# Stacked query and key parts: blocks of sixteen neighbouring partitions, or rows seven apart

## The chip, the cores and the metric

The kernel runs on the 8 cores of one Trainium2 chip, one batch element of 512 tokens by 256 features on each core, with no traffic between the cores. The metric is the device time of the slowest core, in microseconds. Each core has a tensor engine (PE), a vector engine (DVE), a scalar engine (ACT), GpSimd (POOL) and SyncE (SP), which here only issues DMAs, and 16 DMA engines.

## The reference

Four residual blocks on x of shape (8, 512, 256), each gated by a tanh: cross-attention with a context, a transformer block (self-attention and a mixture of 8 experts with the 2 best chosen), cross-attention again, and a mixture of 8 low-rank experts. So there are three attention layers, 0 and 2 with the context as keys and values, 1 with x itself.

```python
x = x + tanh(g_xattn[0]) * L0_xattn(layernorm(x), ctx, ctx, mask, ...)   # attention layer 0
x = x + tanh(g_ffn[0])   * L0_ffn(layernorm(x), ...)                     # attention layer 1, then experts
x = x + tanh(g_xattn[1]) * L1_xattn(layernorm(x), ctx, ctx, ...)         # attention layer 2
x = x + tanh(g_ffn[1])   * L1_ffn(layernorm(x), ...)                     # low-rank experts

# an attention layer, 16 heads of 16 features
scores = einsum('bnlh,bnph->bnlp', q, k) / sqrt(16)
attn   = softmax(scores, axis=-1)
out    = einsum('bnlp,bnph->bnlh', attn, v)
```

All is in float32.

## The kernel before

**Split numbers.** TensorE multiplies in a reduced float32 form (F32R). Each factor is therefore kept as two parts, high and low, whose sum is the full number, and a product is made of three: high by high, and each high by the other's low. For the attention scores the contraction runs over only 16 features of a head, so the three products are stacked along the partitions: `q_stack` holds the parts (high, high, low) of a head's query (`Q_ORDER`), `k_stack` the parts (high, low, high) of its key (`K_ORDER`), and one matmul over 126 partitions sums all three.

**The stacks.** Both have 128 partitions by 16 heads by 512 tokens. Part r (0, 1 or 2) is 16 partitions, one for each feature of a head. In the kernel before, it is the block 16r to 16r + 15. Two more rows, `FILL_ROW` and the next (48 and 49), carry the mask as a fill value, with ones against them, and rows 126 and 127 (`MAX_ROW`) carry the row maximum of the scores for the second pass. All other rows are zero in one of the stacks. GpSimd writes constants into the whole stacks ahead of layers 0 and 2 (L484 and the memset after the experts).

**How the parts come there.** The projections leave the features of four heads in 64 neighbouring partitions of `qk_part`. One DMA (`load_stack`, L380) takes such a group of 64 partitions by 512 tokens, 128 KB, and lays it down as 16 partitions by 4 heads by 512 tokens: 64 runs of 2 KB. A head group (four heads) needs three transfers for q and three for k, a layer has four groups, so a layer has 24. All are issued by SyncE, in the order of the groups, but for two of group 0 in layers 0 and 1 (`STACKED_BY_POOL`, `stack_again`, L502), which GpSimd issues.

**The two passes.** An attention layer runs over 64 units (16 heads, 4 tiles of queries). At step i TensorE makes the scores of unit i (L726) and the vector engine takes their maximum (L1190). After a group of 16 units the maxima are split into two parts, transposed by TensorE (L653), copied by the scalar engine (L942) and put into rows 126 and 127 of `q_stack` by a DMA of 16 KB, `load_max` (L402). In SyncE's order `load_max` of group 0 stands behind all stack transfers of the layer. The second pass, 24 steps behind (`LAG`), makes the scores transposed with the maximum already taken off (L742), the scalar engine takes the exponential (L992), and L796 weighs the values. The first L742 of a layer waits for `load_max` of group 0; the first L726 waits for the six stack transfers of group 0. Small matmuls on the identity (`keep_clock`, L758) fill TensorE in steps 13 to 23.

Between layers 1 and 2 the experts use the memory of the stacks for their weights and intermediates; those are written by the compute engines over all partitions.

Of the kernel before, what the change touches and what calls it, by code (L numbers as in the profile page):

```python
# [11 lines left out]
F32 = mybir.dt.float32  # L12
# [8 lines left out]
P = 128  # L21
CORES, S, D = 8, 512, 256
H, HD = 16, 16
NT, NC = S // P, D // P
GH = 4
# [14 lines left out]
DATA_HIGH_FIRST = ((0, 0), (1, 0), (0, 1))  # L40


FILL_ROW, MAX_ROW = 3 * HD, P - 2
Q_ORDER, K_ORDER = (0, 0, 1), (0, 1, 0)
FILL_AT = 64

# [128 lines left out]
def build(nc, ins, out_d):  # L175
# [10 lines left out]
    def x_act_of(task):  # L186
        return act_reads[x_index[task] + 1]

    def x_dve_of(task):
        return dve_reads[x_index[task] + 1]  # L190
# [170 lines left out]
    def _(sp):  # L361
# [5 lines left out]
        def load_stack(layer, op, g):  # L367

            dst, order = ((q_stack, Q_ORDER), (k_stack, K_ORDER))[op]
            c, rows = g // (CH // GH), slice(GROUP * (g % (CH // GH)), GROUP * (g % (CH // GH)) + GROUP)  # L370
            task = (layer, "QK"[op], c)
            masked = op == 1 and layer == 0
            for part in range(2):
                if part == 0:
                    sp.wait_ge(*((k0_high, c + 1) if masked else (x_act, x_act_of(task))))
                else:
                    sp.wait_ge(*((k0_low, c + 1) if masked else (x_dve, x_dve_of(task))))
                for r in range(len(order)):
                    if order[r] == part and (layer, op, g, r) not in STACKED_BY_POOL:
                        sp.dma_start(dst[HD * r:HD * r + HD, GH * g:GH * g + GH, :].bitcast(F32),  # L380
                                     qk_part[rows, op, part, c, :].bitcast(F32)).then_inc(stack_loaded[g], 16)

        def load_fill(c, which):
# [39 lines left out]
        for layer in range(LAYERS):  # L423
            if layer == 0:
# [6 lines left out]
                for g in range(2):  # L431
                    load_stack(0, 1, g)
                    load_stack(0, 0, g)
# [4 lines left out]
                for g in range(2, NG):  # L438
                    load_stack(0, 1, g)
                    load_stack(0, 0, g)  # L440
# [39 lines left out]
    def _(pool):  # L480
# [14 lines left out]
        def stack_again(layer, op):  # L495

            dst, at = ((q_stack, 1), (k_stack, 2))[op]
            if (layer, op) == (0, 1):
                pool.wait_ge(k0_high, 1)
            else:  # L500
                pool.wait_ge(x_act, x_act_of((layer, "QK"[op], 0)))
            pool.dma_start(dst[HD * at:HD * at + HD, 0:GH, :].bitcast(F32),  # L502
                           qk_part[0:GROUP, op, 0, 0, :].bitcast(F32)).then_inc(again_loaded[layer][op], 16)

        pool.wait_ge(w_low, 3)
        for op in (1, 0):
            stack_again(0, op)
# [43 lines left out]
        for t in range(NT):  # L551
            pool.tensor_scalar(h_res[:, t, :], x_res[:, t, :], mean_var[:, t, 0:1], small[:, 2, t:t + 1],  # L552
                               ALU.subtract, ALU.mult).then_inc(kept, 1)
            if t == 1:
                for op in range(2):
                    stack_again(1, op)
# [834 lines left out]
```

## Time and profile before

| | |
|---|---|
| time, median of 3 runs | 479.65 us (479.58 to 479.91) |
| profiled execution, span of the slowest core | 466.6 us |
| the profiled execution's own time | not listed apart; the median less the span is 13.05 us |
| spans of the 8 cores | 463.9 to 466.6 us |
| TensorE matmul busy | 421.8 us, 90% of the span |
| vector engine busy | 301.6 us, 65% |
| scalar engine busy | 195.4 us, 42% |
| DMA queue of SyncE (q1) | 28.42 MB, 29.0% of 16 engines' span |

The span runs from the first to the last instruction of a core. Busy shares are averages over stages that differ, so a small share says nothing on what one stage waits for. "Idle before" is the time in which an engine stood still ahead of an instruction, and the name behind it is what released it. The DMA share is the summed time of the packets over the time of 16 engines; overlap of packets can bring it above 1. The granted clock is a share of TensorE's full speed: 1.00 is 2.4 GHz and 0.50 is 1.2 GHz.

### The profile page before, as it was taken

To read this page: it belongs to the slowest core of one execution; us is meant where nothing else is said; L and a number is where in the kernel's file an instruction comes from. 1 tells how busy PE (TensorE), PEld (TensorE's weight loads), DVE (VectorE), ACT (ScalarE), POOL (GpSimd) and SP (SyncE) were. 2 spreads that over 40 slices of the span, in tenths; PEclk is the share of its full clock that TensorE was granted. 3 is DMA by queue.
4 is the path that set the end of the run, shared out by engine and by line. 5 is a ranking of instruction groups with operands and counts; after the bars stand their busy time and mean duration, and the time that the engine had idled before them with its cause. 6 is when DMAs were issued, how large, how long until landed. Compare 5 with 4: busy or idle time off the path is not lost.

```text
span 466.6 us, 6155 instructions; the slowest of 8 cores (463.9 to 466.6 us)
## 1 busy us (share of the span) xinstructions
PE 421.8 (90%) x2274; PEld 305.2 (65%) x2274; DVE 301.6 (65%) x577; ACT 195.4 (42%) x358; POOL 136.9 (29%) x103
## 2 busy tenths in 40 slices
PE   5488599999866999999899999999989699999996
PEld 5375465546655645477688888888879375553766
DVE  6936778723557787145867777777767499871445
ACT  1330067774300776845533234223212117678242
POOL 6653540000500400043445456455246500000002
PEclk9687979999979899999899999999999769999998
DMA  7249920000399100061023123210201990000001
GB/s 192 98 71 121 175 117 0 2 3 7 53 121 132 38 1 2 3 194 78 17 119 135 42 94 136 94 44 1 90 1 49 121 109 1 3 0 4 0 2 45
DMA packets 11140, 29.34 MB, mean 63 GB/s; under 512 B 1670, under 2 KB 3462, under 8 KB 10086
## 3 DMA queue, kind: packets, MB, share of 16 engines
q1 hardware_dynamic: 10918, 28.42, 29.0%
q0 software_dynamic: 192, 0.52, 0.8%
q8 instruction: 18, 0.29, 0.3%
q14 instruction: 12, 0.10, 0.1%
HBM read 18.52 MB, written 0.52 MB: 41 GB/s over the span
## 4 chain that ended last, share of the span: by engine, by line
PE 77%; DVE 9%; DMA 8%; issue 2%; ACT 2%; SPq 0%; POOL 0%; DVEq 0%
PE ps L815 17%; PE ps L726 12%; PE ps L742 11%; PE ps L832 10%; PE ps L796 10%; PE ps L758 4%; DMA q_stack<-gates_t 4%; DMA q_stack<-qk_part 3%; DVE neg_max L1190 2%; PE ps L631 2%; DMA k_stack<-qk_part 1%; PE ps L618 1%; PE ps L660 1%; PE ps L780 1%; PE ps L868 1%
## 5 line engine op out<-in xcount | busy, mean ns | idle before, releaser
L1190 DVE TENSOR_REDUCE neg_max<-ps 128x1 f32<-128x512 f32 x192 | 120.1, 682 | 39.0 <-PE ps L726 38.5
L992 ACT ACTIVATE probs<-ps 128x512 f32<-128x512 f32 x192 | 101.4, 599 | 49.4 <-PE ps L742 48.5
L726 PE MATMUL ps<-k_stack,q_stack 126*128 126x512 f32 x192 | 91.4, 504 | 13.8 <-DMA q_stack<-qk_part 7.7
L742 PE MATMUL ps<-q_stack,k_stack 128*128 128x512 f32 x192 | 75.9, 431 | 9.0 <-DMA q_stack<-gates_t 9.0
L726 PEld LDWEIGHTS ps<-k_stack,q_stack 126*128 126x128 f32 x192 | 41.3, 217 | 49.8 <-DVE neg_max L1190 26.0
L742 PEld LDWEIGHTS ps<-q_stack,k_stack 128*128 128x128 f32 x192 | 36.6, 197 | 31.7 <-ACT probs L992 15.8
L1019 ACT ACTIVATE o_t<-ps 128x512 f32<-128x512 f32 x32 | 19.1, 597 | 84.0 <-PE ps L815 84.0
L796 PE MATMUL ps<-probs,v_aug 128*32 128x512 f32 x384 | 51.1, 605 | 0.6 <-ACT probs L992 0.6
L815 PE MATMUL ps<-x_part,k_stack 128*128 128x512 f32 x192 | 47.2, 395 | 0.0
L815 PE MATMUL ps<-x_part,q_stack 128*128 128x512 f32 x192 | 46.6, 392 | 0.0
L758 PE MATMUL ps<-consts 128*128 128x128 f32 x254 | 39.6, 297 | 5.0 <-DMA consts<-in_consts 5.0
L758 PEld LDWEIGHTS ps<-consts 128*128 128x128 f32 x254 | 39.0, 213 | 6.9 <-DMA consts<-in_consts 5.0
L815 PEld LDWEIGHTS ps<-x_part,k_stack 128*128 128x128 f32 x192 | 35.7, 192 | 6.8
L815 PEld LDWEIGHTS ps<-x_part,q_stack 128*128 128x128 f32 x192 | 35.1, 188 | 7.2 <-ACT x_part L928 0.2
L832 PE MATMUL ps<-q_stack 128*128 128x256 f32 x128 | 26.5, 290 | 2.3 <-DVE q_stack L1261 2.3
L593 POOL TENSOR_TENSOR k_stack<-probs,q_stack 128x512 fp32r<-128x512 f32 x2 | 3.0, 1516 | 84.3 <-ACT q_stack L1036 84.3
L832 PE MATMUL ps<-k_stack,qk_part 128*128 128x256 f32 x192 | 25.2, 283 | 1.3 <-POOL qk_part L574 1.3
L832 PEld LDWEIGHTS ps<-k_stack,qk_part 128*128 128x128 f32 x192 | 24.7, 191 | 2.4 <-POOL qk_part L574 1.5
L832 PEld LDWEIGHTS ps<-q_stack 128*128 128x128 f32 x128 | 21.7, 197 | 3.3 <-issue 2.7
L563 POOL TENSOR_TENSOR q_stack<-raw,q_stack 128x512 fp32r<-128x512 f32 x6 | 8.4, 1430 | 42.8 <-ACT q_stack L968 42.8
L552 POOL TENSOR_SCALAR h_res<-x_res,mean_var,small 128x256 f32<-128x256 f32 x4 | 4.8, 1214 | 53.7 <-DVE x_norm L1078 53.6
L1275 DVE TENSOR_TENSOR o_raw<-o_t,ps 128x512 f32<-128x512 f32 x16 | 11.0, 687 | 14.8 <-PE ps L815 14.8
(170 smaller groups left out, 586.1 us busy)
## 6 DMA issues: line engine op xcount, KB each, us to landing
probs<-in_exp_w SPq DMA_DIRECT2D x5, 1536.0 KB, 7.5
raw<-in_exp_w SPq DMA_DIRECT2D x3, 1536.0 KB, 8.2
k_stack<-qk_part SPq DMA_DIRECT2D x34, 128.0 KB, 7.9
q_stack<-qk_part SPq DMA_DIRECT2D x34, 128.0 KB, 8.6
w_raw<-in_att_w SPq DMA_DIRECT2D x9, 256.0 KB, 7.5
raw<-in_lora_w SPq DMA_DIRECT2D x2, 512.0 KB, 3.9
wo<-in_att_w SPq DMA_DIRECT2D x3, 256.0 KB, 8.0
x_res<-in_x SPq DMA_DIRECT2D x1, 512.0 KB, 7.0
```

What stands on the lines that cost most here:

```text
L563: pool.tensor_tensor(e_part[n % 2][1][:, block_cols(i)], raw[n % 3][:, block_cols(i)], e_part[n % 2][0][:, block_cols(i)].bitcast(F32), AL ...
L631: last = pe.matmul(out, w_part[wp][:, m, c, tile(i)], data[ap][:, c, :], start=n == 0, stop=n == 5)
L726: pe.matmul(ps[:, M_BANKS[i % len(M_BANKS)], :], q_stack[0:MAX_ROW, h, t * P:t * P + P], k_stack[0:MAX_ROW, h, :], start=True, stop=True). ...
L742: pe.matmul(ps[:, E_BANK[e], :], k_stack[:, GH * g + j, kt * P:kt * P + P], q_stack[:, GH * g + j, :], start=True, stop=True).then_inc(kq_ ...
L758: pe.matmul(ps[:, PV_BANKS[0], 0:P], ident, ident, start=True, stop=True)
L796: last = pe.matmul(ps[VW * j:VW * j + VW, PV_BANKS[g], :], v_aug[:, kt, GH * g + j, :], probs[:, at % 3, j, :], start=kt == 0, stop=kt == ...
L815: last = pe.matmul(dst[:, f % 2, :], part(e, wp, which)[:, c * FF + f * P:c * FF + f * P + P], x_part[ap][:, c, :], start=k == 0, stop=k == 5)
L832: last = pe.matmul(ps_y[:, t % 2, 0:D], hid_part[e % 2][ap][:, f, t * P:t * P + P], part(e, wp, 2)[:, f * D:f * D + D], start=k == 0, stop ...
L992: act.activation(probs[:, at % 3, e % GH, :], ps[:, E_BANK[e], :], ACT.Exp, scale=SCALE).then_inc(exped, 1)
L1019: act.activation(silu[:, f % 2, :], ps_g[:, f % 2, :], ACT.Silu).then_inc(silu_made, 1)
L1190: dve.tensor_reduce(neg_max[:, n // 16 % 2, t, j:j + 1], ps[:, M_BANKS[i % len(M_BANKS)], :], AX.X, ALU.max, negate=True).then_inc(maxed, 1)
L1275: dve.tensor_tensor(hid[f % 2][:, :], silu[:, f % 2, :], ps_u[:, f % 2, :], ALU.mult)
```

## The change

Part r of a stack no longer lies in the 16 neighbouring partitions from 16r on, but in the partitions r, r + 7, r + 14 and so on to r + 105 (`ROW_STEP`). The three parts lie interleaved over partitions 0 to 107, and the two rows of the fill and the ones move to partitions 3 and 4, which no part uses. Both stacks are laid out alike, so each product of a q row and a k row stays the same; only their order along the contraction changes. The source of each transfer, its size, who issues it and in which order stay as they were, and no instruction is added or moved on any engine.

```diff
--- before.py
+++ after.py
@@ -40,7 +40,8 @@
 DATA_HIGH_FIRST = ((0, 0), (1, 0), (0, 1))
 
 
-FILL_ROW, MAX_ROW = 3 * HD, P - 2
+FILL_ROW, MAX_ROW = 3, P - 2
+ROW_STEP = 7
 Q_ORDER, K_ORDER = (0, 0, 1), (0, 1, 0)
 FILL_AT = 64
 
@@ -377,7 +378,7 @@
                     sp.wait_ge(*((k0_low, c + 1) if masked else (x_dve, x_dve_of(task))))
                 for r in range(len(order)):
                     if order[r] == part and (layer, op, g, r) not in STACKED_BY_POOL:
-                        sp.dma_start(dst[HD * r:HD * r + HD, GH * g:GH * g + GH, :].bitcast(F32),
+                        sp.dma_start(dst[r:r + ROW_STEP * (HD - 1) + 1:ROW_STEP, GH * g:GH * g + GH, :].bitcast(F32),
                                      qk_part[rows, op, part, c, :].bitcast(F32)).then_inc(stack_loaded[g], 16)
 
         def load_fill(c, which):
@@ -499,7 +500,7 @@
                 pool.wait_ge(k0_high, 1)
             else:
                 pool.wait_ge(x_act, x_act_of((layer, "QK"[op], 0)))
-            pool.dma_start(dst[HD * at:HD * at + HD, 0:GH, :].bitcast(F32),
+            pool.dma_start(dst[at:at + ROW_STEP * (HD - 1) + 1:ROW_STEP, 0:GH, :].bitcast(F32),
                            qk_part[0:GROUP, op, 0, 0, :].bitcast(F32)).then_inc(again_loaded[layer][op], 16)
 
         pool.wait_ge(w_low, 3)
```

## Rows read from the trace of the kernel before

**Rows 1.** The page: its first line

```profile
span 466.6 us, 6155 instructions; the slowest of 8 cores (463.9 to 466.6 us)
```

**Rows 2.** The page: the chain that ended last, by line

```profile
PE ps L815 17%; PE ps L726 12%; PE ps L742 11%; PE ps L832 10%; PE ps L796 10%; PE ps L758 4%; DMA q_stack<-gates_t 4%; DMA q_stack<-qk_part 3%; DVE neg_max L1190 2%; PE ps L631 2%; DMA k_stack<-qk_part 1%; PE ps L618 1%; PE ps L660 1%; PE ps L780 1%; PE ps L868 1%
```

**Rows 3.** The chain of waits in time (start us, us, what), layers 0, 1, 2

```profile
30.11 6.76 DMA q_stack<-qk_part
...
51.24 7.47 DMA q_stack<-gates_t
...
125.00 6.81 DMA k_stack<-qk_part
...
144.98 6.54 DMA q_stack<-gates_t
...
364.01 5.05 DMA q_stack<-qk_part
...
382.86 2.41 DMA q_stack<-gates_t
```

**Rows 4.** Timeline of TensorE (start us, us, what [idle before <-releaser])

```profile
36.91 4.16 PE L726 MATMUL ps<-k_stack,q_stack 126*128 126x512 f32 x7 [3.31 <-DMA q_stack<-qk_part]
...
58.75 0.80 PE L742 MATMUL ps<-q_stack,k_stack 128*128 128x512 f32 x1 [4.77 <-DMA q_stack<-gates_t]
...
131.86 1.65 PE L726 MATMUL ps<-k_stack,q_stack 126*128 126x512 f32 x3 [5.60 <-DMA k_stack<-qk_part]
...
151.57 0.50 PE L742 MATMUL ps<-q_stack,k_stack 128*128 128x512 f32 x1 [3.90 <-DMA q_stack<-gates_t]
...
369.10 8.41 PE L726 MATMUL ps<-k_stack,q_stack 126*128 126x512 f32 x14 [4.40 <-DMA q_stack<-qk_part]
...
385.32 0.50 PE L742 MATMUL ps<-q_stack,k_stack 128*128 128x512 f32 x1 [0.39 <-DMA q_stack<-gates_t]
```

**Rows 5.** Timeline of SyncE, layer 0's stack transfers

```profile
28.11 1.32 SPq L380 DMA_DIRECT2D k_stack<-qk_part  x2
...
43.44 1.88 SPq L380 DMA_DIRECT2D q_stack<-qk_part  x3
```

**Rows 6.** DMA view: 131 to 145 us, 357.8 to 358.2, 69.7 to 70.2

```profile
DMA packets 1028, 1.69 MB, mean 121 GB/s; under 512 B 207, under 2 KB 207, under 8 KB 1027
...
q1 hardware_dynamic: 1027, 1.68, 108.6%
...
DMA packets 49, 0.08 MB, mean 190 GB/s; under 512 B 12, under 2 KB 12, under 8 KB 49
...
q1 hardware_dynamic: 49, 0.08, 54.4%
...
DMA packets 10, 0.02 MB, mean 33 GB/s; under 512 B 2, under 2 KB 2, under 8 KB 10
...
q1 hardware_dynamic: 10, 0.02, 8.6%
```

**Rows 7.** Line L380, window 122.9 to 123: one issue and its landing

```profile
L380 SPq DMA_DIRECT2D q_stack<-qk_part x1: 596/596/596, 122.8 to 122.8; - x1
...
DMA to landing us min/median/max: 3.4/3.4/3.4
```

**Rows 8.** The page: reductions of the scores on the vector engine

```profile
L1190 DVE TENSOR_REDUCE neg_max<-ps 128x1 f32<-128x512 f32 x192 | 120.1, 682 | 39.0 <-PE ps L726 38.5
```

**Rows 9.** Windows: us, busy PE PEld DVE ACT POOL, clock, DMA share, GB/s

```profile
57.00:63.60 6.60, 4.85 (x11) 3.81 (x12) 2.94 (x5) 2.99 (x5) 4.18 (x5) 0.50 0.72 283
385.30:392.00 6.70, 6.68 (x30) 3.77 (x31) 6.54 (x13) 5.03 (x10) 0.00 (x0) 1.00 0.00 0
```

**Rows 10.** Line L742 in windows 58:110, 150:200, 385:440: first and last start

```profile
L742 PE MATMUL ps<-q_stack,k_stack x64: 389/398/796, 58.8 to 105.9; 128*128 128x512 f32 x64
...
L742 PE MATMUL ps<-q_stack,k_stack x64: 389/398/793, 151.6 to 198.0; 128*128 128x512 f32 x64
...
L742 PE MATMUL ps<-q_stack,k_stack x64: 389/398/793, 385.3 to 430.7; 128*128 128x512 f32 x64
```

## The prediction

> **What bounds the kernel now.** I read the page first, then the chain of waits in order of time, then TensorE's timeline around each DMA that the chain names, and last the DMA packets themselves. The span is 466.6 us [rows 1]. The median of the timed runs is 479.65 us; the profiled execution has no time of its own shown, so what lies around its span is taken as 479.65 - 466.6 = 13.05 us, which this change does not touch. A time below is the span's sum plus 13.05.
>
> The page's chain by line shows TensorE nearly everywhere, but also three DMA entries: q_stack<-gates_t 4%, q_stack<-qk_part 3%, k_stack<-qk_part 1% [rows 2]. In order of time these are six pieces, two at the head of each of the three attention layers [rows 3]. The first of a pair is the last stack transfer of head group 0: issue to landing 6.76, 6.81 and 5.05 us. The second is load_max of group 0, 16 KB: 7.47, 6.54 and 2.41 us. The reader should see that the same 16 KB take 2.41 us in layer 2 and three times that in layer 0: nothing in the transfer differs, so the rest is a queue in front of it.
>
> TensorE stands still for these pieces: 3.31 and 4.77 us in layer 0, 5.60 and 3.90 in layer 1, 4.40 and 0.39 in layer 2 [rows 4], 22.4 us in all. This is the whole stake, apart from the clock.
>
> Why is there a queue? SyncE issues stack transfers at 1.88 us for three, 0.63 each [rows 5]. In the stretch 131 to 145 us of core 0 the queue q1 moves 1.68 MB with its engines booked at 108.6% of 16: always full, at 121 GB/s [rows 6]. A 128 KB transfer is then served in 131/121 = 1.08 us. Work comes each 0.63 us and leaves each 1.08 us, so 24 transfers of a layer pile up some 24 x 0.45 = 11 us of backlog. The first of a layer, which finds nothing ahead, lands after 3.4 us [rows 7]: 1.1 us of service and 2.3 us that no service time changes.
>
> **The change part by part.**
>
> Nothing is added, removed or reordered on any engine. Each stack transfer keeps its source (64 neighbouring partitions), its bytes and its 64 runs of 2 KB; only the 16 destination partitions move, from 16 neighbours to every seventh one of 0 to 107. The two constant rows move from 48 and 49 to 3 and 4, in transfers of two target rows as before, which land long before anything waits for them; cost nothing. The matmuls still contract 126 or 128 partitions, so their time (L726, L742) cannot move.
>
> What is the service time of a stack transfer when the target rows are spread? No row shows it, so it is bounded. From below: the 2 KB packets. In the full queue 1027 records share 1.086 x 16 x 14 us = 243 us, and 207 of them are small ones: 243/820 = 297 ns for a 2 KB packet if the small ones take nothing, 237 if all take alike; I say about 290. At the start of layer 2's first two stack transfers, before the queue fills, the same kind of packet takes 0.544 x 16 x 0.4 us / 37 = 94 ns, and for the gates_t transfer (SBUF to SBUF too, two neighbouring target rows) 0.086 x 16 x 0.5 us / 8 = 86 ns [rows 6]. So engines and the reading of the 64 source rows manage 90 ns; they slow to 290 only after some packets are under way, as a crowd of 16 engines on a few neighbouring rows behind a short buffer would. Four packets an engine at 94 ns is S = 0.38 us. From above: nothing changes, S = 1.08. I take S = 0.5, near the fast end, since two of three rows stand there and reads are shown not to bind at first; anything under 0.63 empties the queue as fast as SyncE fills it.
>
> The Trainium skill, SBUF — State Buffer, section on Door 1 (the DMA port swizzle), says that bandwidth goes by how many of 16 ports the partitions reach, that rows 0 to 15 reach four of them and 0 to 63 only eight; its figure for 16 partitions is 104 GB/s, and the trace agrees with 121. By its port formula the rows 7 apart reach 14 ports with at most two engines on one. What in it speaks against a full gain is that the source is 64 partitions, eight ports, 196 to 218 GB/s: S would be 0.60 to 0.67 us, an estimate from that page. With S = 0.6 the sum below would come to 460.2 us.
>
> *Layer 0.* Group 0 needs six transfers (four by SyncE, two by GpSimd), issued from 28.11, the last at 30.11. With S = 0.5 the last lands at max(30.11 + S, 28.11 + 6S) + 2.3 = 33.4 (before: 30.11 + 6.76 = 36.87). TensorE is busy until 36.91 - 3.31 = 33.60, so the scores start there: 3.3 us gained, all of that idle time. Then what is late next is the other chain. The scores' stage is set by the vector engine's reductions (682 ns each [rows 8]) and shifts as a whole. TensorE reaches its first transposed score (L742) at 58.75 - 4.77 = 53.98, shifted to 50.7. load_max is issued at 51.24 - 3.3 = 47.9 (SyncE has finished its stack issues at 43.44 + 1.88 = 45.3, so it is free) and lands 2.41 later, with no queue: 50.35. So L742 starts at 50.7 in place of 58.75: 8.05 us gained in the layer.
>
> *Layer 1.* Issues from 122.8 (the transfer of [rows 7]) to 125.00. Landing max(125.5, 122.8 + 3.0) + 2.3 = 128.1, before 131.81: 3.7 gained; TensorE has been idle since 126.3, so some 1.9 us of wait stay. First L742: by its own pace 151.57 - 3.90 = 147.67, shifted to 144.0; by load_max 144.98 - 3.7 + 2.41 = 143.7. It starts at 144.0: 7.6 us gained.
>
> *Layer 2.* The three transfers of q for group 0 wait for q itself; the last goes out at 364.01 and lands at 364.01 + 0.5 + 2.3 = 366.8, before 369.06: 2.25 gained. First L742: pace 384.93 - 2.25 = 382.7; load_max 382.86 - 2.25 + 2.41 = 383.0. It starts there: 2.25 gained in the layer, since load_max hardly queued here.
>
> Sum 8.05 + 7.6 + 2.25 = 17.9 us.
>
> *The clock.* After the idle 4.77 us the granted clock is 0.50 (1.2 GHz) from 57.0 to 63.6; in layer 2, with 0.39 us of idle before L742, it is 1.00 (2.4 GHz) from 385.3 on [rows 9]. The 64 L742 of a layer start over 58.8 to 105.9 = 47.1, 151.6 to 198.0 = 46.4 and 385.3 to 430.7 = 45.4 us [rows 10]. The work is the same, so the cold stretch costs 1.7 us in layer 0 and 1.0 in layer 1, and both idle times that come ahead of it are gone above. I count the 2.7. The cold stretch at the scores' start falls where DVE paces; I count it nothing, though it may give up to 1 us.
>
> Total 17.9 + 2.7 = 20.6: 479.65 - 20.6 = 459.05, say 459.0 us. The low end: S at 0.38 gives layer 1 the bound max(125.38, 125.08) + 2.3 = 127.7, 0.5 more, layer 2 0.1 more, and up to 2 x 1 us from the clock at the scores' start: 456.4; I take 455.5. Around the three heads nothing else waits for these DMAs: the mixture of experts between layers 1 and 2 reads no stack transfer and simply comes earlier.
>
> **The rivals.**
>
> *Reads take over halfway.* Sixteen engines read 64 neighbouring rows, and the 94 ns were seen for 0.4 us only. Take S = 0.85 us. Layer 0: landing 28.11 + 5.1 + 2.3 = 35.5, 1.4 gained; L742 by pace at 53.98 - 1.4 = 52.6; the queue drains at 28.11 + 24 x 0.85 + 2.3 = 50.8, so it does not hold load_max: 6.15 gained. Layer 1: 130.2, 1.6 gained, L742 at 146.1, 5.5 gained. Layer 2: 364.01 + 0.85 + 2.3 = 367.2, 1.85. Sum 13.5, and half the clock's 2.7: 464.8 us. The point to see: even S = 0.85 wins most of the second waits.
>
> *Nothing opens up.* The 290 ns might be what 16 engines take from SBUF to SBUF wherever the rows lie; gates_t, fast on two neighbouring rows, speaks for it in that nearness alone is not slow. Against it are the 94 ns with 16 engines. Then the time is 479.65 us, no change.
>
> *Slower: the issue becomes the queue.* SyncE's 0.63 us an issue is for neighbouring target rows; if stepped rows cost its descriptor work twice, 1.28 us, then load_max, which stands behind all stack issues in SyncE's order, goes out late. Layer 0: 24 issues from 28.11 end at 58.8, + 2.41 = 61.2 in place of 58.75, +2.5. Layer 1: 22 issues from 122.8, 151.0 + 2.41 = 153.4 in place of 151.57, +1.9. Layer 2: 18 issues from 364.01 - 2 x 0.63 = 362.75 end at 385.8, + 2.41 = 388.2 in place of 385.32, +2.9. Time 479.65 + 7.3 = 486.9. It decides from about 1.2 us an issue (28.11 + 24x + 2.41 = 58.75). Against it: count and size of the runs stay the same.
>
> **How the numbers follow.** Forecast (S under 0.65) 0.76; reads halfway 0.14; nothing opens up 0.06; slower 0.04. The likeliest gives 459.0. The range 455.5 to 466 takes in both ends of S down to the halfway case, and leaves out some 0.15. About 0.2% (1 us) is what a measurement of this kernel can tell from no change. Faster 0.90, same 0.06, slower 0.04.
>
> **What would show it.** Right: packets of 2 KB in the stack stretches near 90 to 150 ns, the DMA share there under 0.7 in place of 1.09, landings of the last stack transfers of a layer after about 3 us; no TensorE idle ahead of the first L742 of layers 0 and 1 beyond 0.5 us; about 2 us of idle left ahead of the first L726 of layers 1 and 2; clock 1.00 behind the first L742. Wrong: packets still near 290 ns (nothing opens), or SyncE issues well over 0.63 us (the slower case), or the waits gone but the 64 L742 of layer 0 still spread over 47 us (the clock term).

## The result, and the profile after

The changed kernel took 461.8 us against 479.62 us, a ratio of 0.9624 (95% interval 0.9605 to 0.9643): 3.8% faster. Measured again on another chip beside the kernel before, it took 447.25 us against 468.4, a ratio of 0.9555 (0.9540 to 0.9571): 21.2 us faster. The forecast was 459.0 us, 20.6 us faster.

The two pairs differ because of the clock, and the numbers can't be read without this: in the first comparison the cores of the changed kernel ran some 160 us of attention layers 0 and 1 at a granted clock of 0.81. The profile of the kernel before has no such stretch. That its times of 479.65 us had one is inferred: wherever a run lists both, the time is 1.8 to 1.95 us more than the span of the slowest core, so 479.65 us belongs to a span near 478, and in the last set of runs the cores of the kernel before with a mean clock near 0.89 span 474 to 479 us, those near 0.95 span 462 to 467.

The page of the first profile of the changed kernel: its first line, the clock in 40 slices, SyncE's queue, and the chain by line. Below it, in a second fence, a row of the windows view of the same run, core 0 (us; busy PE, PEld, DVE, ACT, POOL; clock; DMA share; GB/s).

```profile
span 460.3 us, 6155 instructions; the slowest of 8 cores (456.2 to 460.3 us)
...
PEclk9778888888878888899999999999999879999998
...
q1 hardware_dynamic: 10918, 28.42, 19.3%
...
PE ps L816 18%; PE ps L727 12%; PE ps L743 11%; PE ps L797 11%; PE ps L833 10%; PE ps L759 5%; DVE neg_max L1191 2%; PE ps L632 2%; DMA q_stack<-qk_part 1%; PE ps L661 1%; PE ps L781 1%; PE ps L654 1%; PE ps L619 1%; PE ps L642 1%; PE ps L772 1%
```

```profile
60.00:80.00 20.00, 20.00 (x96) 10.82 (x93) 14.00 (x25) 12.35 (x23) 0.00 (x0) 0.81 0.01 2
```

Against [rows 1, 2] the reader should see three things. Of the three DMA entries of the chain only one is left, q_stack<-qk_part with 1% in place of 3%. The queue q1 moves the same 28.42 MB in 19.3% of 16 engines' span, where the table of before had 29.0%: the same bytes cost the engines a third less. And the clock has digits of 8 (one is a 7) from slice 4 to slice 17; 0.81 in the row below, with TensorE busy for all 20 us there.

For this reason the steps are read from the second profile of the changed kernel, which ran without such a stretch, on its slowest core. First the pieces of DMA in its chain, then TensorE's timeline at the heads of the layers, then SyncE's timeline and the landing of the last stack transfer of layer 0, under it the landing of the same transfer in the kernel before (issued at 44.7 us), then the DMA view of 118 to 126 us.

```profile
29.41 4.18 DMA q_stack<-qk_part
...
113.92 3.77 DMA k_stack<-qk_part
...
345.15 2.66 DMA q_stack<-qk_part
...
361.35 2.25 DMA q_stack<-gates_t
```

```profile
33.63 0.96 PE L727 MATMUL ps<-k_stack,q_stack 126*128 126x512 f32 x3 [0.73 <-DMA q_stack<-qk_part]
...
117.74 1.65 PE L727 MATMUL ps<-k_stack,q_stack 126*128 126x512 f32 x3 [2.56 <-DMA k_stack<-qk_part]
...
347.85 0.96 PE L727 MATMUL ps<-k_stack,q_stack 126*128 126x512 f32 x3 [1.99 <-DMA q_stack<-qk_part]
...
363.64 0.50 PE L743 MATMUL ps<-q_stack,k_stack 128*128 128x512 f32 x1 [0.23 <-DMA q_stack<-gates_t]
```

```profile
42.74 1.88 SPq L381 DMA_DIRECT2D q_stack<-qk_part  x3
46.34 0.67 SPq L403 DMA_DIRECT2D q_stack<-gates_t  x1
...
DMA to landing us min/median/max: 2.6/2.6/2.6
...
DMA to landing us min/median/max: 13.4/13.4/13.4
```

```profile
DMA packets 1000, 1.65 MB, mean 206 GB/s; under 512 B 198, under 2 KB 198, under 8 KB 999
...
q1 hardware_dynamic: 999, 1.64, 72.6%
```

The six pieces of [rows 3] are four: load_max has gone from the chain in layers 0 and 1. The last stack transfer of group 0 lands after 4.18, 3.77 and 2.66 us in place of 6.76, 6.81 and 5.05. The idle time of [rows 4] is 0.73, 2.56 and 1.99 us ahead of the first scores, and 0.23 us ahead of the first transposed ones in layer 2; layers 0 and 1 have none there. SyncE issues three transfers in 1.88 us as in [rows 5], but the last of layer 0 lands after 2.6 us in place of 13.4: the backlog of 11 us is gone. The queue stands at 72.6% with 206 GB/s; [rows 6] had 108.6% with 121. A 2 KB packet takes at most 0.726 x 16 x 8 us / 801 = 116 ns (801 are the 999 packets less the 198 small ones), against 297 by the same sum.

The stages in TensorE's timeline, median over the cores, in us. The stages "to" end with the start of the named matmul, the second passes with the end of their last one:

| stage | before | after, second profile | gain | forecast |
|---|---|---|---|---|
| start to first L726 (L727 after), layer 0 | 36.3 | 33.3 | 3.0 | 3.3 |
| to first L742 (L743), layer 0 | 21.7 | 15.3 | 6.4 | 4.75 |
| the 64 of the second pass, layer 0 | 47.3 | 46.4 | 0.9 | 1.7 |
| to first L726, layer 1 | 25.6 | 22.6 | 3.0 | 3.7 |
| to first L742, layer 1 | 19.6 | 14.7 | 4.9 | 3.9 |
| second pass, layer 1 | 46.8 | 46.5 | 0.3 | 1.0 |
| to first L726, layer 2 (with the experts) | 170.7 | 168.2 | 2.5 | 2.25 |
| to first L742, layer 2 | 16.1 | 15.5 | 0.6 | 0 |
| second pass and the rest | 81.3 | 81.5 | -0.2 | 0 |
| span | 465.3 | 444.0 | 21.3 | 20.6 |

### The profile page after: what moved, and what is told of

It is laid out like the page before. It is cut to its first block, busy times and chain, and to the rows that moved or that the text cites. A ratio compares the mean times of both kernels' runs of the same rounds, so it can differ in the third digit from the quotient of the medians.

```text
span 460.3 us, 6155 instructions; the slowest of 8 cores (456.2 to 460.3 us)
## 1 busy us (share of the span) xinstructions
PE 433.5 (94%) x2274; PEld 310.6 (67%) x2274; DVE 302.0 (66%) x577; ACT 198.3 (43%) x358; POOL 136.9 (30%) x103
## 3 DMA queue, kind: packets, MB, share of 16 engines
q1 hardware_dynamic: 10918, 28.42, 19.3%
## 4 chain that ended last, share of the span: by engine, by line
PE 83%; DVE 9%; DMA 4%; issue 2%; ACT 2%; SPq 0%; POOL 0%; DVEq 0%
PE ps L816 18%; PE ps L727 12%; PE ps L743 11%; PE ps L797 11%; PE ps L833 10%; PE ps L759 5%; DVE neg_max L1191 2%; PE ps L632 2%; DMA q_stack<-qk_part 1%; PE ps L661 1%; PE ps L781 1%; PE ps L654 1%; PE ps L619 1%; PE ps L642 1%; PE ps L772 1%
## 5 line engine op out<-in xcount | busy, mean ns | idle before, releaser
L993 ACT ACTIVATE probs<-ps 128x512 f32<-128x512 f32 x192 | 103.9, 599 | 46.5 <-PE ps L743 45.4
L727 PE MATMUL ps<-k_stack,q_stack 126*128 126x512 f32 x192 | 92.7, 508 | 5.3 <-DMA q_stack<-qk_part 2.3
L743 PE MATMUL ps<-q_stack,k_stack 128*128 128x512 f32 x192 | 78.1, 443 | 0.2 <-DMA q_stack<-gates_t 0.2
L727 PEld LDWEIGHTS ps<-k_stack,q_stack 126*128 126x128 f32 x192 | 41.1, 216 | 45.6 <-DVE neg_max L1191 32.3
L797 PE MATMUL ps<-probs,v_aug 128*32 128x512 f32 x384 | 56.7, 667 | 0.4 <-ACT probs L993 0.4
L743 PEld LDWEIGHTS ps<-q_stack,k_stack 128*128 128x128 f32 x192 | 38.8, 209 | 23.4 <-ACT probs L993 18.0
L759 PE MATMUL ps<-consts 128*128 128x128 f32 x254 | 41.8, 309 | 4.9 <-DMA consts<-in_consts 4.9
L759 PEld LDWEIGHTS ps<-consts 128*128 128x128 f32 x254 | 41.5, 225 | 6.8 <-DMA consts<-in_consts 4.9
L594 POOL TENSOR_TENSOR k_stack<-probs,q_stack 128x512 fp32r<-128x512 f32 x2 | 3.0, 1524 | 81.3 <-ACT q_stack L1037 81.3
L797 PEld LDWEIGHTS ps<-probs,v_aug 128*32 128x32 f32 x384 | 7.8, 111 | 19.7 <-ACT probs L993 14.6
```

The costliest lines, as they stand in the source:

```text
L727: pe.matmul(ps[:, M_BANKS[i % len(M_BANKS)], :], q_stack[0:MAX_ROW, h, t * P:t * P + P], k_stack[0:MAX_ROW, h, :], start=True, stop=True). ...
L743: pe.matmul(ps[:, E_BANK[e], :], k_stack[:, GH * g + j, kt * P:kt * P + P], q_stack[:, GH * g + j, :], start=True, stop=True).then_inc(kq_ ...
L759: pe.matmul(ps[:, PV_BANKS[0], 0:P], ident, ident, start=True, stop=True)
L797: last = pe.matmul(ps[VW * j:VW * j + VW, PV_BANKS[g], :], v_aug[:, kt, GH * g + j, :], probs[:, at % 3, j, :], start=kt == 0, stop=kt == ...
L993: act.activation(probs[:, at % 3, e % GH, :], ps[:, E_BANK[e], :], ACT.Exp, scale=SCALE).then_inc(exped, 1)
```

## The experiments

In e1 to e7 and in the second measurement of the changed kernel the times of either kernel are those without the clock of 0.81, and the ratios are from these. In e8 to e11 some cores of nearly every execution had it, the kernel before among them (479.92 us), so these four have no ratio and e8, e9 and e10 are read from the cores that ran without it. The expectations of e1 to e4 are reckoned from 479.65 us, where the kernel before took 468.15 us beside them: compare what each gains, not the times.

**Which target rows make a transfer slow (e1, e4, e10).** Three kernels change the partitions of a part and nothing else.

```diff
 # e1: rows three apart, FILL_ROW 48       e10: rows four apart, FILL_ROW 64
+    return slice(r, r + 3 * (HD - 1) + 1, 3)
+    return slice(r, r + 4 * (HD - 1) + 1, 4)
 # e4: blocks of sixteen at 0, 32 and 64, FILL_ROW 48
+    return slice(32 * r, 32 * r + HD)
```

Rows three apart:

> Rows three apart (part r in r, r+3 ... r+45) with the two constant rows at 48 and 49: the same 48 rows filled as in the blocks, but interleaved. Theory A (the waits come from too few target rows' ports, and the low clock of 0.81 from about 30 us on comes from the faster burst of stack transfers): at most three of sixteen target rows share a port in place of four, so 2 KB packets of the stack transfers fall from about 290 ns to between 150 and 225, service 0.6 to 0.9 us a transfer, the first scores of layers 0 and 1 still 1.5 to 3 us earlier; the clock of 0.81 appears or not with the burst; 463 to 470 us. Rival B (the low clock comes from where the rows lie in the matmul's contraction): the same rows are filled as before, so the clock stays at 1.00 outside of the idle stretches and the time is 453 to 458 us. Rival C (denser work of TensorE at the heads of the layers brings the low clock): low clock as in the kernel with rows seven apart, 463 to 466 us.

Blocks of neighbours at other places:

> Blocks of sixteen neighbours at rows 0, 32 and 64 in place of 0, 16 and 32, so each transfer still goes to sixteen neighbouring rows. Theory A (neighbouring rows share few ports): packets stay at 240 to 300 ns, waits as before, no low clock, 476 to 480 us (a little may come from the third part, which lies on other ports than the first two). Rival B (row placement in the contraction sets the clock): the low clock of 0.81 appears with the old waits, 485 to 490 us. Rival D (it is a matter of which rows are used, not of nearness): packets fall under 150 ns and the time under 470 us.

Rows four apart:

> Rows four apart (part r in r, r+4 ... r+60, constants at 64 and 65): two target rows in each group that shares a port, over half of the partitions, where rows seven apart have one or two over nearly all. If the count of engines on one port sets the packet (290 ns for four, 225 for three in the kernel with rows three apart), a 2 KB packet takes 150 ns at most in a full queue, a transfer 0.6 us, just under SyncE's 0.63: no backlog, and the time is that of rows seven apart within 1 us, 447 to 448.5 us, with group 0 landing 0.3 to 0.6 us later. If the spread over all partitions counts, it lies between three apart and seven apart, 449 to 450 us.

e1 took 452.12 us against 468.15, a ratio of 0.9649 (0.9621 to 0.9677): 16.0 us faster, less than the 21.2 of rows seven apart. e4 took 467.64 against 468.15, 0.9990 (0.9977 to 1.0003): no change. e10 took 459.93 against 479.92 with the low clock on other cores; its undisturbed cores have a median span of 444.8 us, where rows seven apart have 444.0. The DMA view of each in a stretch full of stack transfers, e1 first (36 to 48 us), then e4 (129 to 143), then e10 (core 4, 118 to 126), and under it TensorE's first scores of layer 1 in e10:

```profile
DMA packets 1071, 1.76 MB, mean 147 GB/s; under 512 B 210, under 2 KB 210, under 8 KB 1071
...
q1 hardware_dynamic: 1071, 1.76, 108.9%
```

```profile
DMA packets 1023, 1.68 MB, mean 120 GB/s; under 512 B 207, under 2 KB 207, under 8 KB 1022
...
q1 hardware_dynamic: 1022, 1.67, 108.7%
```

```profile
DMA packets 1004, 1.66 MB, mean 208 GB/s; under 512 B 203, under 2 KB 203, under 8 KB 1002
...
q1 hardware_dynamic: 1002, 1.64, 70.7%
...
116.73 0.98 PE L732 MATMUL ps<-k_stack,q_stack 126*128 126x512 f32 x3 [2.87 <-DMA k_stack<-qk_part]
```

By the sum used above a 2 KB packet takes 1.089 x 16 x 12/861 = 243 ns in e1, 1.087 x 16 x 14/815 = 299 in e4, and 0.707 x 16 x 8/799 = 113 in e10, where the kernel before had 297 and the changed one 116. In e1 and e4 the queue is full, in the other two it isn't, so there SyncE's issue sets the rate and the 113 and 116 ns are what the packets take at that rate. e1's 243 ns lies outside the 150 to 225 that its expectation had.

The order is that of how many of the sixteen target rows share a group of four partitions, counted with the group 32 further up: four in the blocks wherever they lie, three at most in rows three apart, two at most in rows four and seven apart. Without the group 32 further up the count is four, two, one and one, in the same order; that e1's packet is 0.82 of the blocks' speaks for three of four, but no run parts the two counts. Rows four apart lie in half of the partitions and do as well as rows seven apart over nearly all. So at this rate of issue it is the crowd on one group that counts and not the spread. e1 fills the same 48 rows as the kernel before and is 16 us faster, e4 fills others and is not: which rows of the contraction hold numbers has no weight.

The grouping is that of the Trainium skill, SBUF — State Buffer, section on Door 1: partition bits 2 to 4 and 6 choose the port. With four target rows on a port the blocks' packets give 4 x 2048/297 ns = 28 GB/s a port, where the page has 27. But the page lets the bandwidth go by how many ports are reached, and its figure for eight is 189 to 218 GB/s. By its formula rows three apart and rows four apart reach eight each, and the trace has 147 GB/s in a full queue for the first and 208 in one that isn't full for the second. Here the fullest port decides, not the number of them.

e1 also tests the sum of the rival "Reads take over halfway", though its service is slow for another cause. It is 131/147 = 0.89 us a transfer where the rival took 0.85, and the gain is 16.0 us where the rival had 13.5 and half of 2.7: at half the remedy most of the second waits are gone, as that sum said.

**Does the low clock belong to the change (e2, e3, the kernel again).**

```diff
 # e2: layer == 2 (FILL_ROW 48)            e3: layer < 2 (FILL_ROW 3)
+    return slice(r, r + 7 * (HD - 1) + 1, 7) if layer == 2 else slice(HD * r, HD * r + HD)
+    return slice(r, r + 7 * (HD - 1) + 1, 7) if layer < 2 else slice(HD * r, HD * r + HD)
```

Layer 2 alone:

> Rows seven apart in attention layer 2 alone; layers 0 and 1 in blocks of sixteen. Theory A: layer 2's share of the gain alone, 2.3 us, and up to 1 us from the clock: 476.5 to 477.5 us; layers 0 and 1 as before with the clock at 1.00 or 0.50, mean clock about 0.94. If row placement alone (B) brought the low clock, layer 2 would show 0.81 too and the time would be 479 to 482 us.

Layers 0 and 1 alone:

> Rows seven apart in attention layers 0 and 1, blocks in layer 2. Theory A and C: the low clock of 0.81 from about 30 to 192 us as in the changed kernel, mean clock about 0.90, and only layer 2's 2.3 to 3 us missing: 463.5 to 464.8 us. If the low clock were chance, it would be missing here and the time would be about 454 us.

The changed kernel again:

> The changed kernel, unchanged, on another chip. If the low clock of 0.81 between 30 and 192 us that its first profile shows belongs to the kernel, it comes again and the time is 461 to 462 us. If it belongs to that chip or that hour, and rows seven apart in layers 0 and 1 alone (449.8 us against 468.15) tell the truth, the clock is 1.00 outside of the idle stretches and the time is 468.15 less 18.4 less 4.4, that is 445 to 447 us.

e2 took 463.74 against 468.15 (0.9904, 0.9885 to 0.9923), 4.4 us less where 2.3 and up to 1 from the clock were expected; e3 took 449.78 (0.9602, 0.9579 to 0.9626), 18.4 us less; the changed kernel 447.25 against 468.4. None of the three profiles shows 0.81, and theories A and C, that the faster burst of transfers or the denser work at the heads of the layers brings it, fell. The parts add up to 22.8 against 21.2 us measured together on another chip, which the three intervals (0.9, 1.1 and 0.7 us) just allow. That the stretch comes to the old layout too is shown by one execution of e8, which has the blocks of before. The rows are core 0 and core 4 of that execution in the same 20 us:

```profile
60.00:80.00 20.00, 20.00 (x95) 10.70 (x94) 15.81 (x30) 13.42 (x26) 3.52 (x4) 0.81 0.02 9
...
60.00:80.00 20.00, 20.00 (x106) 10.10 (x108) 18.13 (x33) 15.02 (x30) 4.17 (x5) 1.00 0.07 25
```

Same program, same moment, clock 0.81 and 1.00. With the blocks, rival B (the rows' place in the contraction) falls too. What sets the clock isn't settled here; it is not the change.

**What the wait for load_max waits for (e5, e9).** Both keep the blocks, and so the slow transfers.

```diff
 # e5: SyncE issues load_max of group 0 ahead of the stacks of groups 2 and 3
+                load_max(0, 0)
                 sp.wait_ge(k_set, 2)
 # e9: the scalar engine issues it on its own queue, SyncE does not
+            if (kind, i) == ("N", 0):
+                act.wait_ge(x_act, x_act_of((stage, "N", 0)))
+                act.dma_start(q_stack[MAX_ROW:MAX_ROW + 2, 0:GH, :].bitcast(F32),
+                              max_rows.bitcast(F32)).then_inc(max_loaded[0], 16)
```

> Blocks of sixteen as before, but SyncE issues load_max of group 0 after the stack transfers of groups 0 and 1 and ahead of those of groups 2 and 3. If the second wait of a layer is only the queue in front of load_max, it goes without any faster transfer: 4.8 us in layer 0, 3.9 in layer 1, 0.4 in layer 2, and 2.7 from the clock behind them, 456 to 458 us where the kernel before has 468. The first waits of 3.3, 5.6 and 4.4 us stay. Rival: the transfers of groups 2 and 3 now come late for step 32, and 2 to 5 us go there: 460 to 465 us.

> Blocks of sixteen with slow stack transfers as before, but the scalar engine issues load_max of group 0 on its own queue, right behind its copy, in place of SyncE. If the second wait is the queue of stack transfers in front of load_max on the same rings, it lands after some 3 us and the wait goes with every stack transfer as slow as before: 4.8, 3.9 and 0.4 us, and 3 us from the clock, 456 to 458 us; the first waits of 3.3, 5.6 and 4.4 us stay. That would put the rest of the 21 us, some 9 to 10, on the first waits. Rival: the 16 KB share the DMA engines with the full queue and land late all the same, 464 to 468 us.

e5 took 476.96 us against 468.4, a ratio of 1.0182 (1.0163 to 1.0201): slower by 8.6 us, outside both expectations. TensorE's timeline of layer 0 in e5, and SyncE's:

```profile
62.80 0.80 PE L730 MATMUL ps<-k_stack,q_stack 126*128 126x512 f32 x1 [4.94 <-DMA q_stack<-qk_part]
...
74.45 0.50 PE L746 MATMUL ps<-q_stack,k_stack 128*128 128x512 f32 x1 [3.05 <-DMA q_stack<-gates_t]
...
50.69 0.66 SPq L402 DMA_DIRECT2D q_stack<-gates_t  x1
...
52.76 2.38 SPq L380 DMA_DIRECT2D k_stack<-qk_part  x3
```

The first transposed scores come 5.0 us earlier (16.7 us behind the first scores in place of 21.7), as expected, so the wait is indeed the queue. But SyncE now sits at load_max until 50.69 and only then issues groups 2 and 3. TensorE waits 4.94 us for group 2 and 3.05 for the load_max of group 1, which has got into the same queue, and the second pass of layer 0 takes 55.7 us in place of 47.3; those of layers 1 and 2 are longer too. The wait is not taken away, only moved, and the time from 37 to 50 us, in which the transfers of groups 2 and 3 went before, is lost to them. This order did not mend it; the faster transfer does.

e9 took 482.99 where the kernel before had 479.92 in that set. On the cores without the low clock the first transposed scores of layer 0 come 1.0 us later than in the kernel before (22.7 in place of 21.7), those of layer 1 2.0 later. Core 4, the chain's piece of load_max, the DMA view of 50.5 to 57.5 us with its rate in 40 slices of 0.175 us, and the queues q1 and q10 (the scalar engine's) in that of 57.6 to 58.3:

```profile
50.41 8.90 DMA q_stack<-gates_t
...
GB/s 105 187 176 35 164 152 47 176 176 82 117 176 94 117 176 94 105 176 94 176 105 152 94 129 140 222 340 223 351 351 246 269 340 328 351 492 737 129 421 609
DMA packets 718, 1.51 MB, mean 216 GB/s; under 512 B 109, under 2 KB 109, under 8 KB 692
...
q1 hardware_dynamic: 718, 1.51, 109.0%
...
q1 hardware_dynamic: 33, 0.30, 116.0%
q10 hardware_dynamic: 10, 0.02, 6.5%
```

The 16 KB are issued at 50.41, and for 7 us no packet of q10 moves (the view has q1 alone); the first ones come at 57.6. So a second queue does not pass the backlog of the first: of the two expectations, the rival's mechanism won. The test has a flaw: with load_max gone from SyncE's order, the weights and the first expert (256 KB three times, 1.5 MB) are issued before it, from 44.6 us, and stand in front too. The rate tells the two apart. For 25 slices, to 54.9 us, it is that of the slow stack transfers, from there on two to three times that: so some 4 us of the 7 are the stacks' backlog, the rest are weights and the start of the expert. Nor is the order of issue kept to the end: while q10 moves its 16 KB, q1 moves 0.30 MB of the expert's 1.5 MB in the same 0.7 us.

**The clock's term (e6, e8).** Blocks as before, with small matmuls in the wait for load_max.

```diff
+                    if e == 0 and layer < 2:
+                        keep_clock((20, 16)[layer])     # e8; (36, 30) in e6
                     if e % 16 == 0:
                         pe.wait_ge(max_loaded[g], 16 * (layer + 1))
```

> Blocks of sixteen as before; 36 and 30 small matmuls on the identity stand in the wait for load_max of layers 0 and 1, so that TensorE works through the idle time, which itself stays. It measures the clock's term alone. By the prediction's own sum: the stretch at 0.50 behind the first L742 goes, 1.7 us in layer 0 and 1.0 in layer 1, 465 to 466 us against 468.15. Rival: the clock falls anyway, or falls at another place, and the time is the same.

e6 took 471.2 against 468.4, 1.0061 (1.0040 to 1.0082): slower. TensorE's timeline shows why:

```profile
52.46 8.20 PE L760 MATMUL ps<-consts 128*128 128x128 f32 x72
60.41 0.48 PE L744 MATMUL ps<-q_stack,k_stack 128*128 128x512 f32 x1
```

The 36 small matmuls (two entries each) last 8 us, 0.22 a piece, and run past the landing: the first transposed scores come 2.5 us later than in the kernel before in layer 0 and 3.2 later in layer 1. The second passes behind them are shorter, 45.6 and 45.7 us in place of 47.3 and 46.8, but the fill costs more. So with fewer of them:

> Blocks of sixteen, the wait for load_max of layers 0 and 1 filled with 20 and 16 small matmuls (0.22 us each by the run before, where 36 and 30 took 8.0 us and ran past the landing by about 3 us), so 4.4 and 3.5 us, inside the idle 4.8 and 3.9. The wait keeps its length and only the clock behind it changes: the 64 L742 of layer 0 start over 45.5 us in place of 47.1 and those of layer 1 over 45.4 in place of 46.4, so 465 to 466 us against 468.3. Rival: the fill brings nothing, since the clock falls elsewhere: 468.

e8 on core 4, first and last start of the 64 of the second pass in layers 0 and 1:

```profile
L744 PE MATMUL ps<-q_stack,k_stack x64: 389/397/793, 58.0 to 103.6; 128*128 128x512 f32 x64
...
L744 PE MATMUL ps<-q_stack,k_stack x64: 389/397/793, 149.3 to 194.9; 128*128 128x512 f32 x64
```

45.6 and 45.6 us, where [rows 10] has 47.1 and 46.4. e8 took 477.48 us against 479.92. The waits keep their length (21.7 and 19.6 us from the first scores to the first transposed ones, as before). So the clock of 0.50 behind the idle time costs 1.5 and 0.8 us (1.3 and 0.8 by the medians over the cores), against the 1.7 and 1.0 that the prediction took from the rows. The median span of the undisturbed cores is 462.0 us in place of 465.3. That is 1 us more than the two, and lies in the last stage, which the fill doesn't touch and which differs by 2 us from core to core.

**Filling what is left (e7, e11).** Rows seven apart, with small matmuls ahead of the first scores' wait in layers 1 and 2.

```diff
+                    if i == 0:
+                        keep_clock((0, 15, 15)[layer])   # e7; (0, 7, 7) in e11
                     if i % (GH * NT) == 0:
```

> Rows seven apart, and 15 small matmuls ahead of the wait for the first stack transfers in layers 1 and 2, where 1.9 us of idle time are left. If this rest of idle time still lets the clock fall at the heads of layers 1 and 2, the fill gives 0.5 to 2 us against the changed kernel of the same call; if the vector engine sets the pace there, nothing.

> Rows seven apart and 7 small matmuls (1.5 us) ahead of the wait of 1.9 us for the first stack transfers of layers 1 and 2. With 15 of them (3.3 us) the clock stayed at 1.00 at the head of layer 1 but the fill ran past the landing by 1.4 us, and the time was 446.8 against 447.25. If the clock stays up with 7 as well, the overrun is saved: 444.5 to 446 us. Otherwise 447.

e7 took 446.76 us, the changed kernel in the same set 447.25: 0.1% apart, which isn't to be told from nothing. The traces show a gain and a cost of the same size. In the changed kernel's second profile the clock falls to 0.50 for 3 to 4 us at the head of layer 1 on three of the eight cores, and these take 15.5 to 15.7 us from the first scores to the first transposed ones, the others 14.7. In e7 it falls on none, and all take 14.6. But the first scores of layer 1 start 0.6 us later (23.2 us behind the second pass in place of 22.6), as the fill runs past the landing. e11 took 461.05 in the set with the low clock, where the only neighbour is the kernel before at 479.92, and 461.05/479.92 = 0.961 is close to the 0.9624 of the changed kernel in the first comparison. Its expectation of 444.5 to 446 us could not be tested, since no execution ran without the low clock. In e11 the fill ends where the wait does:

```profile
125.38 2.04 PE L761 MATMUL ps<-consts 128*128 128x128 f32 x14
127.55 1.08 PE L729 MATMUL ps<-k_stack,q_stack 126*128 126x512 f32 x3
```

and the idle time of 1.9 us is down to 0.1, but the transfers land no earlier. Neither is a version that beats the changed kernel by a measured amount.

## Why the prediction was right, and where it was not

**The queue and its service.** Right. The forecast had full-queue packets of 290 ns fall to 90 to 150, the DMA share under 0.7, the last landing after 3 us: measured 116 ns, 0.73 (just over), 2.6 us. By the packets a transfer takes 4 x 116 ns = 0.46 us, near the S = 0.5 of the forecast. For the crowded start of a layer S was too low. There the last of the six transfers lands 6.2 us behind the first issue in layer 0 (27.41 to 33.59 on the slowest core) and 5.9 in layer 1, where the sum had 5.3 for both, as if S were 0.61 to 0.65. The engines are not full then: from 29 to 32 us SyncE's queue stands at 41.9% and GpSimd's at 37.1%, together 79%. What holds the transfers back isn't shown. So from the first issue to the first scores layer 0 gained 2.6 us (8.8 to 6.2) in place of 3.3; the other 0.4 of the table's 3.0 is that these cores issued earlier. The first stage of layer 1 gained 3.0 in place of 3.7, with 2.56 us of idle time left in place of 1.9.

**The second waits.** Right in place and near in size. Both are gone (4.77 and 3.90 us), load_max lands after 2.25 us in layer 2 where 2.41 was taken. e5 shows that they were the queue's.

**The clock.** The mechanism was right behind the first transposed scores, and a term at the scores' start was left at nothing; the two misses have opposite signs. Behind the first transposed scores I took 1.7 + 1.0 = 2.7 us; e8 has 1.5 + 0.8, and the changed kernel itself only 0.9 + 0.3 = 1.2. Its second passes take 46.4 and 46.5 us at full clock, where those of e8 take 46.0 and 45.9 on the same measure. The half microsecond arises within the first eight L743 of a pass (4.8 us in place of 4.3). A likely reason is that the wait had let the vector engine run ahead (in e8 it stands idle for 4.3 us at once there); that is argued and not tested.

At the scores' start I counted nothing, or up to 1 us a layer at the low end, on the ground that the vector engine paces there. It doesn't while the clock is 0.50. The kernel before has 0.50 from 36.9 to 43 us, the changed one 1.00 from 33.6 to 40.9, and the same four matmuls in that stretch, before and after, take

```profile
40.88 1.91 PE L649 MATMUL ps<-wo,consts 128*128 128x256 f32 x4
...
37.04 1.03 PE L650 MATMUL ps<-wo,consts 128*128 128x256 f32 x4
```

The stage of layer 0 gained 6.4 us, 1.6 more than its idle 4.8, and that of layer 1 gained 4.9 where 3.9 was idle, or 4.0 on the three cores where the clock still falls. By the medians the term that I left at nothing is 2.6 us, against 1.5 us too many behind the transposed scores.

**What lies around the span.** This step failed, and only by luck without harm. I took 479.65 - 466.6 = 13.05 us as time around the span that no change touches. It is 1.8 us, by every run that lists both; the other 11 are the stretch at clock 0.81, which the timed runs must have had and the profiled execution had not. So the span and the time that the sum joined came from different clocks. With the stretch in both kernels the difference came out smaller (17.8 us in place of 21.2) and still inside the range. Part of the reason stands in the traces: the stretch ends at 191 to 193 us in every trace that has it, whatever the kernel has reached by then. The second pass of layer 1 ends at 194 us in the changed kernel's first profile, nearly all of it inside, and is 5.7 us longer than at full clock. In e8's core 0, with the blocks, it ends at 207, and is 3.7 us longer than on the cores without the stretch. Being faster, the changed kernel has more of its work in the slow stretch. The forecast's sign "clock 1.00 behind the first L742" came true in the second profile alone. A gap of 13 us between span and time should have been a question and not a constant.

**The rivals.** Reads that take over halfway would have left packets at some 210 ns; they are at 116 with 206 GB/s read from 64 neighbouring partitions. The issue of stepped rows is as quick as before, 1.88 us for three. By the Trainium skill, SBUF — State Buffer, section on Door 1, 64 source partitions give 196 to 218 GB/s, which puts a transfer at 0.60 to 0.67 us, an estimate. The crowded starts, at 0.61 to 0.65, would fit it, and later SyncE issues one each 0.63 us, so the runs can't tell whether the reads set a bound there. The prediction has the trace agree with the page's 104 GB/s for 16 partitions; its 121 is a sixth above it.

## What to carry to other kernels

In a full queue a DMA into sixteen neighbouring partitions cost two and a half times one into rows apart (297 and 116 ns a packet), and moving the rows cost nothing elsewhere, since their order is free along a contraction. It is seen in the packets: share of the queue x 16 x window / packets, a full queue with a low rate. Look then not at that DMA's own wait but at the small ones issued later; and compare the time with the span before treating the difference as fixed.

## What the runs showed of the hardware that was not expected

- A DMA issued on the scalar engine's queue did not start for 7 us while SyncE's queue had work that was issued earlier (e9).
- Two layouts of target rows that reach as many ports by the port formula, three and four apart, moved 147 GB/s in a full queue and 208 in one that wasn't (e1, e10).
- A granted clock of 0.81, neither 0.50 nor 1.00, for some 160 us (31 to 193 us of core 0 in the changed kernel's first profile), on all cores in one execution and on one half of them in another, in either layout, and over at 191 to 193 us in every trace that has it. Between the sets of runs the kernel before differs by 479.6 - 468.3 = 11.3 us and the changed one by 461.8 - 447.25 = 14.6.
- The 2 KB packets into sixteen neighbouring rows are fast for the first 0.4 us (94 ns, [rows 6]) and slow only when the traffic lasts (297 ns). 16 KB into two neighbouring rows ran at 86 ns a packet.
